# Dividing an attention mask into exact bf16 parts on GpSimd so that bf16 matmuls pick its rows

## The chip, the cores and the metric

The kernel runs on the 8 NeuronCores of one Trainium2 chip. Core 2b + h works on batch element b and returns half h of its tokens; nothing is exchanged between cores. Each core has five engines with a queue of its own: TensorE (PE; its weight loads are listed apart as PEld), VectorE (DVE), ScalarE (ACT), GpSimd (POOL) and SyncE (SP, which here only issues DMAs). Engines run side by side and wait for one another through semaphores. The metric is the device time of the slowest core in microseconds (us).

## The reference, cut to what matters

Two layers over x of 4 x 1024 tokens x 128 features. Layer 0 (called layer one here, as the change does) is a causal attention of 16 heads of 64, followed by a routed block that works on 127 chosen tokens of each batch element; the second layer is another attention of 16 heads of 8 and a mixture of experts. The change touches the first attention, in whose time it puts work, and the routed block:

```python
weights = (x @ router_w)[..., 0] + router_b[0]
topv, topi = jax.lax.top_k(weights, k)              # k = 128
sel_idx = jnp.sort(topi[:, :kc], axis=1)            # kc = 127
x_sel = x[bidx, sel_idx]
m = attention_mask[:, 0]                            # 512 x 512, 0 or -1e9
m_sel = m[bidx[:, :, None], sel_idx[:, :, None], sel_idx[:, None, :]]
hn = rmsnorm(x_sel, ln1)
sc = jnp.einsum('bhqd,bhkd->bhqk', q, kk) / np.sqrt(hd)   # q, kk: rotated projections of hn
a = jax.nn.softmax(sc + m_sel[:, None], axis=-1)
```

The mask is an input, so its values count as any float32 numbers; `m_sel` is its chosen rows and of these the chosen columns.

## The kernel before, in words

**Head pairs.** The first attention works through NP = 8 pairs of heads, n = 0 to 7, in a loop `for n in range(NP): for m in range(NI)` that every engine's program runs in the same order. NI = 12 items m: m = 0 to 3 belong to the first half of the queries (c = 0, key tiles j = 0 to 3), m = 4 to 11 to the second half (c = 1, j = 0 to 7). For an item PE makes the scores of a key tile (`st_item`), ACT takes their exponential for both heads (`exp_item`, L1341), and PE multiplies it with the values (`pv_item`). In its program PE makes the scores of item m+1 ahead of the value product of item m; the scores of item m+1 wait for the exponential of item m, since both use the same two banks. Between them stand the row maxima of this pair and the next (`max_item`, reduced by VectorE at L1632) and the next pair's projections.

**What POOL does there.** The softmax sums need the exponentials of all key tiles added up. The exponentials of j = 0 are written into a sum tile, those of j > 0 into one of three ring buffers (`ring0`, slot in `SLOT`), and POOL adds each of the latter to the sum, two instructions per item, one per head (`add_up`, L606). An exponential that writes a ring slot waits for POOL's second add of the slot's last user. The slots follow each other by three in the order of the items m = 1, 2, 3, 5, 6, ..., 11, so the item m=11 and the item m=1 of the next pair use the same slot. At m = 9 POOL also multiplies an older pair's output by its inverse sums (`normalise`, 1024 columns), in pair 1 it prepares weights of the second layer. In the last pair VectorE takes half of the adds. POOL's queue is strictly in order: what is written behind an add in its program starts behind it.

**The routed block.** VectorE ranks the tokens and writes `pick`, a 0/1 matrix token x slot in 8 tiles; `mask_pick3` is a fourth tile for the mask, made from it. PE gathers the chosen tokens with `pick`. Then, while VectorE normalises and rotates q and k, PE picks the mask's rows: `masks_of(c)` for the four column tiles c sums over four row tiles r the product of a mask tile (the stationary operand) and `picked(r)` (the moving one). Three of the four groups stand ahead of the transposes of q and k, the fourth behind them. ACT copies the result to `mask_rows`; a second set of four matmuls picks the columns; VectorE adds the mask to the scores of 16 heads. `mask_in` is loaded whole at the start. The line L692 is a helper that records nearly all matmuls (`mm`), and in the rows the tile name `room` stands for all parts of one large buffer: sums, ring, outputs, `pick`. `banks` are the accumulators.

The two lines at the core of the picking, before:

```python
for r in range(MC):
    last = mm(side[:, c * P:(c + 1) * P], mask_in[:, r, c * P:(c + 1) * P], picked(r), start=r == 0, stop=r == MC - 1)
```

Of the kernel before, what the change touches and what calls it, by code (L numbers as in the profile page):

```python
# [11 lines left out]
BF16 = mybir.dt.bfloat16  # L12
# [3 lines left out]
P = 128  # L16
# [12 lines left out]
MS = 512  # L29
MC = MS // P  # L30
# [145 lines left out]


SHIFTED_FROM = 2
PT_ON_DVE = 1
ROW_PE = {"contexts": 1, "contexts_T": 2, "wo": 3, "w1": 4, "r2_row": 5, "w2": 6}  # L180
ROW_ACT = {"contexts_T": 1, "w1": 2, "gelu": 3}
# [66 lines left out]
def adaln_kernel(nc, i, out):  # L248
# [7 lines left out]
    with ExitStack() as ctx:  # L256
        def sb(name, shape, dt=F32):
            return ctx.enter_context(nc.sbuf_tensor(name, shape, dt))
# [32 lines left out]
        mask_in = sb("mask_in", [P, MC, MS])  # L291
# [34 lines left out]
        def at(kib, size):  # L326
            return room[:, int(kib * 256):int((kib + size) * 256)]
# [14 lines left out]
        k_diag = at(0, 2).rearrange("p (h s) -> p h s", h=GH)  # L342
        gelu = at(4, 2).rearrange("p (c s) -> p c s", c=FC)
        v_s = at(2, 0.5)
# [5 lines left out]
        pickT = at(44, 4)  # L350
# [37 lines left out]
        ws = sb("ws", [P, 1])  # L388
        mask_pick3 = sb("mask_pick3", [P, SLOTS])
        mask_rows = sb("mask_rows", [P, MC, SLOTS])  # L390
        mask_sel = sb("mask_sel", [P, SLOTS])
        trig_r = sb("trig_r", [P, 2, HD // 2])
        hn = sb("hn", [P, D])
        hnT = sb("hnT", [P, SLOTS])
        qk_s = sb("qk_s", [P, 2, D])
        rot_s = sb("rot_s", [P, 2, D])
        q_sT = sb("q_sT", [P, SLOTS])
        r1 = sb("r1", [P, 1])
# [12 lines left out]
        def v1_columns(j, head):  # L411
# [20 lines left out]
        side = bank[5]  # L432
# [9 lines left out]
                 ln_a rstd_a ln_a1 lna_mm hT_a qk_proj v_proj q_evac k_evac v_evac qb_cast kb_cast s_mm row_max neg_max mrow_mm mrow_evac st_mm expd pv  # L442
                 added0 added o_out den_stored den_loaded inv_den inv_stored inv_loaded o_norm
                 op1_mm x_a rstd_b h_norm w_col w_in_h w_row_mm larger nb_mm pick thr_part thr_mm unpicked h_mod gather_mm xs
                 pick3_mm pick3 pickT_mm pickT hn hnT_mm hnT mask_mm mask_rows msel_mm qkv_mm r1 v_s rot_s qk_sT_mm q_sT k_diag
                 sc_mm sc_max sc_exp pT_mm pT pT_dve row_pe row_act row_dve x_kept sct_mm x_read x_b
                 ln_c ln_c1 lnc_mm hT_c hTq pj_mm v1_mm roped added_rot high rest middle low low1 v1 stack_fills stack_init stack_stored stack_rows stack_mm stack_q
                 s1_mm row_max1 nmax_hl mrow1_mm mrow1 st1_mm expd1 pv1 o1_raw ctx_raw ctx1 x_own
# [4 lines left out]
        def sem(name):  # L453
            return sems[name]
# [142 lines left out]
        def _(pool):  # L597
# [20 lines left out]
            def add_up(n, m):  # L618
                c, j, lo = EXP_ITEMS[m]
                if j:  # L620
                    pool.wait_ge(sem("expd"), NI * n + m + 1)
                    if j == 1:
                        pool.wait_ge(sem("pv"), NI * n + m)
                    elif n != LAST:
                        pool.wait_ge(sem("added"), NA * n + ADDED[m] - 1)
                    sv = p_sum[(2 * n + c) % 3][:, :, lo:]
                    if n == LAST:
                        if j > 1:
                            pool.wait_ge(sem("added0"), NA * n + ADDED[m] - 1)
                        tt(sv[:, 0, :], sv[:, 0, :], ring0[SLOT[m]][:, 0, 0:HALF - lo], ALU.add).then_inc(sem("added0"), 1)  # L630
                        return
                    tt(sv[:, 0, :], sv[:, 0, :], ring0[SLOT[m]][:, 0, 0:HALF - lo], ALU.add).then_inc(sem("added0"), 1)
                    pool.wait_ge(sem("added0"), NA * n + ADDED[m])
                    tt(sv[:, 1, :], sv[:, 1, :], ring0[SLOT[m]][:, 1, 0:HALF - lo], ALU.add).then_inc(sem("added"), 1)
# [6 lines left out]
            def prepare_weights():  # L641
# [7 lines left out]
                pool.wait_ge(sem("const_in"), 32)  # L649
                pool.tensor_copy(cnt[:, :, 3], const("tile")).then_inc(sem("prepared"), 1)  # L650

            for n in range(NP):
                for m in range(NI):
                    add_up(n, m)
                    if m == 9 and 0 < n < LAST:
                        normalise(n - 1)
                    if m == 9 and n == 1:
                        prepare_weights()
# [31 lines left out]
        def _(pe):  # L690
            def mm(dst, lhsT, rhs, start=True, stop=True):
                return pe.matmul(dst, lhsT, rhs, start=start, stop=stop)  # L692
# [14 lines left out]
            for a in range(2):  # L707
                last = mm(bank[0][:, a:a + 1], wmod[:, 0, a * D:(a + 1) * D], silu_c[:, 0:1])
# [246 lines left out]
            for u in range(1, T):  # L955
                for t in range(u):
                    last = mm(bank[2][:, u:u + 1], larger[t][:, (u - t) * P:(u - t + 1) * P], ones_bf[:, 0:1], start=t == 0, stop=t == u - 1)
# [4 lines left out]
            for t in range(T):  # L962
                if t % 4 == 0:
                    pe.wait_ge(sem("pick"), t // 4 + 1)
                last = mm(bank[4][:, 0:D + 1 + HD], pick[:, t, :], h_room[:, t, :], start=t == 0, stop=t == T - 1)
# [3 lines left out]
            for t in range(MC, T):  # L969
                last = mm(bank[7][:, 0:SLOTS], const("last_row"), pick[:, t, :], start=False, stop=t == T - 1)  # L970
# [3 lines left out]
            def picked(c):  # L974
                return pick[:, c, :] if c < MC - 1 else mask_pick3[:, :]

            pe.wait_ge(sem("hn"), 1)
            pe.transpose(bank[2][:, 0:SLOTS], hn[:, :], eye).then_inc(sem("hnT_mm"), 1)
            pe.wait_ge(sem("pick3"), 1)

            def masks_of(c):
                for r in range(MC):
                    last = mm(side[:, c * P:(c + 1) * P], mask_in[:, r, c * P:(c + 1) * P], picked(r), start=r == 0, stop=r == MC - 1)
                return last

            pe.wait_ge(sem("hnT"), 1)
# [10 lines left out]
            for g in range(NG):  # L997
                rows = slice(32 * g, 32 * g + 32)
# [6 lines left out]
                if g == 0:  # L1005
                    pe.wait_ge(sem("mask_rows"), 1)
                    for c in range(MC):
                        last = mm(bank[2][:, 0:SLOTS], mask_rows[:, c, :], picked(c), start=c == 0, stop=c == MC - 1)
# [5 lines left out]
            def values_mix(n):  # L1014
                if n == PT_ON_DVE:
                    pe.wait_ge(sem("pT_dve"), 1)
                else:
                    pe.wait_ge(sem("pT"), n if n > PT_ON_DVE else n + 1)
                for head in range(GH * n, GH * n + GH):
# [39 lines left out]
            for c in range(FC):  # L1059
                last = mm(bank[0][:, c * SLOTS:(c + 1) * SLOTS], w1[:, c * P:(c + 1) * P], hnT[:, :])  # L1060
# [5 lines left out]
            for c in range(FC):  # L1066
                last = mm(bank[1][:, 0:D], gelu[:, c, :], w2[:, c, :], start=c == 0, stop=c == FC - 1)
            last.then_inc(sem("row_pe"), 1)
            pe.wait_ge(sem("row_dve"), ROW_DVE["processed"])
            for c in range(C):  # L1070
                for t in range(4 * c, 4 * c + 4):
                    last = mm(bank[2 + c][:, (t % 4) * P:(t % 4 + 1) * P], pickT[:, t * P:(t + 1) * P], proc[:, :], start=False, stop=t == 4 * c + 3)
# [16 lines left out]
            for c in range(C):  # L1089
                for t in range(4 * c, 4 * c + 4):  # L1090
                    last = mm(bank[4 + c][:, (t % 4) * P:(t % 4 + 1) * P], hT[:, t * P:(t + 1) * P], attn_w[:, 2, :])
# [195 lines left out]
        def _(act):  # L1287
# [110 lines left out]
            for n in range(NG):  # L1398
                act.wait_ge(sem("sc_max"), n + 1)
                if n < SHIFTED_FROM:  # L1400
                    for hh in range(4 * n, 4 * n + 4):
# [110 lines left out]
        def _(dve):  # L1512
# [369 lines left out]
            def masked(n):  # L1882
# [3 lines left out]
                most = dve.tensor_reduce(sc_max[:, heads], sc[:, heads, :], AX, ALU.max, negate=True)  # L1886
                if n < SHIFTED_FROM:
                    most.then_inc(sem("sc_max"), 1)
# [7 lines left out]
            dve.tensor_scalar(unpicked[:, :], w_col[:, :], bank[1][:, 2 * P:2 * P + 1], None, ALU.is_le).then_inc(sem("unpicked"), 1)  # L1896
            dve.wait_ge(sem("pT_mm"), PT_ON_DVE + 1)
            dve.tensor_copy(pT[:, 4 * PT_ON_DVE:4 * PT_ON_DVE + 4, :], bank[4 + PT_ON_DVE].rearrange("p (a s) -> p a s", a=4)).then_inc(sem("pT_dve"), 1)
            for n in range(SHIFTED_FROM, NG):
                heads = slice(4 * n, 4 * n + 4)  # L1900
# [264 lines left out]
```

## Time and profile before

| | |
|---|---|
| median of 3 runs | 513.94 us (513.54 to 514.39) |
| the profiled execution | 512.86 us |
| its span, slowest core (core 3) | 511.1 us |
| spans of the cores | 506.0 to 511.1 us |
| PE busy | 464.1 us (91%) |
| DVE, ACT, POOL busy | 313.4, 231.8, 182.8 us (61, 45, 36%) |
| first attention | about 20 to 310 us |
| routed block | about 310 to 365 us |

The span runs from the first to the last instruction of the program on the core; 1.8 us of the execution's time lie around it. A share of busy time is a mean over stages with different limits, and PE's matmuls are pipelined with modelled ends, so a busy PE isn't a PE at its peak. Which engine sets the time is read from waits: in a row of the timeline the bracket names how long the engine was idle ahead of it and who released it.

### The profile page before, as it was taken

What the parts mean: (1) busy time and instruction counts of PE and PEld (TensorE: products, weight loads), DVE (VectorE), ACT (ScalarE), POOL (GpSimd) and SP (SyncE); (2) the same over time, 40 slices, a digit from 0 to 9 for tenths busy, and PEclk for the clock granted to TensorE, in tenths of its full rate; (3) what the DMA queues carried; (4) which work ended last, traced back from release to release, by engine and by line L of the source; (5) the groups of instructions that cost most, each with busy time, mean ns of one, the idle gap of its engine ahead of it and who ended that gap; (6) DMA issues with size and microseconds to landing.
All of it is one profiled execution on the core that took longest, in us unless ns stands there. A gap on an engine that the chain in (4) does not pass through costs nothing.

```text
span 511.1 us, 9334 instructions; the slowest of 8 cores (506.0 to 511.1 us)
## 1 busy us (share of the span) xinstructions
PE 464.1 (91%) x3644; PEld 219.2 (43%) x3644; DVE 313.4 (61%) x675; ACT 231.8 (45%) x401; POOL 182.8 (36%) x188
## 2 busy tenths in 40 slices
PE   2889999899999999999999998999799888888887
PEld 1434443443444344443446675568441222222225
DVE  5663645855536446354463376764589988888727
ACT  3533343343344443443432211144541888887663
POOL 3034636738829468296391222303016100000000
PEclk9989999999999999999999997997985999999899
DMA  6667101001001010010011000000006300000000
GB/s 152 164 121 248 59 2 39 6 1 43 2 3 44 1 43 1 3 44 1 2 42 42 4 0 1 10 1 1 0 23 181 122 1 2 1 1 1 2 2 21
DMA packets 23763, 18.35 MB, mean 36 GB/s; under 512 B 11884, under 2 KB 19884, under 8 KB 23592
## 3 DMA queue, kind: packets, MB, share of 16 engines
q1 hardware_dynamic: 23720, 17.76, 13.1%
q8 instruction: 29, 0.48, 0.4%
q14 instruction: 14, 0.11, 0.1%
HBM read 14.82 MB, written 2.93 MB: 35 GB/s over the span
## 4 chain that ended last, share of the span: by engine, by line
PE 67%; DVE 13%; ACT 8%; POOL 6%; issue 5%; DMA 1%; SPq 0%; ACTq 0%; POOLq 0%; DVEq 0%
PE banks L692 65%; POOL room L606 6%; DVE pmax L1978 3%; ACT room L1483 3%; ACT room L1289 2%; DVE part_max L1632 2%; ACT room L1341 2%; DVE room L1750 1%; PE banks L696 1%; DMA x<-in_x 1%; PE banks L1190 1%; DVE h L1569 0%; DVE room L1521 0%; DVE stats L1557 0%; DVE stats L1922 0%
## 5 line engine op out<-in xcount | busy, mean ns | idle before, releaser
L692 PE MATMUL banks<-room 50*128 50x256 bf16 (+15 forms) x1418 | 253.8, 428 | 20.3 <-ACT room L1341 4.2
L606 POOL TENSOR_TENSOR room<-room 128x512 f32<-128x512 f32 (+5 forms) x158 | 157.8, 1002 | 176.9 <-PE banks L692 112.5
L692 PEld LDWEIGHTS banks<-room 128*64 128x64 f32 (+5 forms) x1418 | 80.7, 134 | 150.4 <-issue 72.6
L1341 ACT ACTIVATE room<-banks 128x1024 f32<-128x1024 f32 (+1 forms) x96 | 77.9, 811 | 147.5 <-PE banks L692 139.2
L1632 DVE TENSOR_REDUCE part_max<-banks 128x2 f32<-128x1024 f32 (+2 forms) x96 | 91.5, 958 | 75.7 <-PE banks L692 75.5
L1978 DVE TENSOR_REDUCE pmax<-banks 128x2 f32<-128x1024 f32 x64 | 75.0, 1219 | 4.4 <-PE banks L692 4.1
L1483 ACT ACTIVATE room<-banks 128x512 f32<-128x512 f32 x128 | 69.5, 598 | 14.9 <-PE banks L692 12.9
L1289 ACT ACTIVATE room<-banks 128x512 f32<-128x512 f32 (+3 forms) x80 | 45.6, 572 | 44.0 <-PE banks L692 37.1
L692 PE MATMUL banks<-room,v 128*9 128x256 f32 x512 | 40.1, 385 | 1.6 <-ACT room L1289 1.1
L692 PE MATMUL banks<-hT,w_qkv 128*128 128x512 f32 x64 | 32.4, 632 | 0.2 <-ACT hT L1292 0.2
L692 PEld LDWEIGHTS banks<-masks 64*128 64x128 bf16 x512 | 24.5, 95 | 18.2 <-issue 9.1
L692 PE MATMUL banks<-room,ones_bf 64*128 64x512 bf16 (+1 forms) x192 | 32.0, 325 | 0.0
L692 PE MATMUL banks<-masks 64*128 64x128 bf16 (+1 forms) x512 | 32.0, 204 | 0.0
L692 PE MATMUL banks<-idle 128*128 128x512 bf16 x90 | 27.1, 432 | 0.0
L1623 DVE CAST room<-room 128x512 bf16<-128x512 f32 x16 | 6.8, 428 | 27.5 <-ACT room L1289 27.5
L1617 DVE COPY room<-banks 128x512 f32<-128x512 f32 x16 | 11.0, 690 | 11.6 <-PE banks L692 11.6
L692 PE MATMUL banks<-w_out,room 128*128 128x128 f32 x128 | 16.8, 289 | 0.5 <-DVE room L1521 0.5
L692 PEld LDWEIGHTS banks<-w_qkv,hT 128*128 128x128 f32 x128 | 15.0, 191 | 4.6 <-DVE room L1617 4.5
L692 PEld LDWEIGHTS banks<-hT,w_qkv 128*128 128x128 f32 x64 | 11.4, 196 | 12.7 <-issue 12.7
L692 PE MATMUL banks<-w_qkv,hT 128*128 128x128 f32 x128 | 16.7, 282 | 0.0
L692 PEld LDWEIGHTS banks<-w_out,room 128*128 128x128 f32 x128 | 15.5, 199 | 2.3 <-issue 1.3
L692 PEld LDWEIGHTS banks<-room,ones_bf 64*128 64x128 bf16 x192 | 9.9, 95 | 13.8 <-issue 11.5
(291 smaller groups left out, 378.1 us busy)
## 6 DMA issues: line engine op xcount, KB each, us to landing
room<-softmax_inverses SPq DMA_DIRECT2D x14, 256.0 KB, 3.8
room<-k_stack SPq DMA_DIRECT2D x3, 512.0 KB, 6.1
w_qkv<-in_L_attn_w_qkv SPq DMA_DIRECT2D x6, 224.0 KB, 5.1
k_stack<-room SPq DMA_DIRECT2D x6, 192.0 KB
mask_in<-in_attention_mask SPq DMA_DIRECT2D x1, 1024.0 KB, 9.6
rope<-rope_constants SPq DMA_DIRECT2D x1, 1024.0 KB, 9.4
room<-q_stack SPq DMA_DIRECT2D x3, 256.0 KB, 7.7
q_stack<-room SPq DMA_DIRECT2D x6, 96.0 KB
```

The lines of the kernel that those rows point to most:

```text
L606: return pool.tensor_tensor(dst, a, b_, op)
L692: return pe.matmul(dst, lhsT, rhs, start=start, stop=stop)
L696: last = pe.transpose(dst[:, t * P:(t + 1) * P], src[:, t, :], eye)
L1190: last = pe.transpose(dst[:, t * P:(t + 1) * P], o_raw[u % 2][:, t * P:(t + 1) * P], eye)
L1289: return act.activation(dst, src, ACT.Copy)
L1341: act.activation(dst, banks[1][:, :, lo:HALF], ACT.Exp, scale=SCALE0).then_inc(sem("expd"), 1)
L1483: act.activation(ring1[n % RING1], bank[ST1_BANK[n % 3]], ACT.Exp, scale=SCALE).then_inc(sem("expd1"), 1)
L1617: dve.tensor_copy(kT[n % 2][:, half_cols(c)], bank[projection_bank(n, 1, c)]).then_inc(sem("k_evac"), 1)
L1623: dve.tensor_copy(q_bf[:, half_cols(c)], qT[n % 2][:, half_cols(c)]).then_inc(sem("qb_cast"), 1)
L1632: dve.reduce_max(part_max[:, :, t, c], banks[max_pair(n, m)][:, :, 0:w], AX).then_inc(sem("row_max"), 1)
L1750: dve.tensor_scalar(larger[t][:, first - t * P:last - t * P], w_row[:, first:last], w_col[:, t:t + 1], None, ALU.is_gt, ALU.add, accum_out ...
L1978: dve.reduce_max(pmax1[:, :, g, QT * (u % 4) + t, c], banks[(0, 3)[USE1["max", m] % 2]][:, :, :], AX).then_inc(sem("row_max1"), 1)
```

## The change

The mask is divided on POOL into parts that bf16 holds exactly. The upper 16 bits of a float32 number are a bf16 number; `upper_halves` views them at every second 16-bit element. One division of a row tile r copies the upper halves of what is left of the mask into `mask_parts`, waits for that copy, and subtracts it from what is left, in place. Two divisions leave a third part that is itself its upper half. With four row tiles this makes eight divisions, sixteen POOL instructions of 512 columns. They stand in the head pairs n = 2 to 5, one row tile per pair, behind the adds of m = 3 (first part) and of m = 6 (second part).

In the routed block each float32 matmul of `masks_of` becomes three bf16 ones, on the two parts and on the upper halves of what is left, with the upper halves of `picked(r)` (0 or 1, exact) as moving operand: 48 matmuls in place of 16. PE gets a wait for all divisions ahead of the transpose of `hn`.

```diff
+MASK_PARTS_AT = {3: 0, 6: 1}
+def upper_halves(a):
+    return a.bitcast(BF16)[:, 1::2]
...
+        mask_parts = sb("mask_parts", [P, 2, MC, MS], BF16)
...
+            def part_of_mask(r, part):
+                left = mask_in[:, r, :]
+                link(pool.tensor_copy(mask_parts[:, part, r, :], upper_halves(left)))
+                tt(left, left, mask_parts[:, part, r, :], ALU.subtract).then_inc(sem("mask_parts"), 1)
+
             for n in range(NP):
                 for m in range(NI):
                     add_up(n, m)
+                    if m in MASK_PARTS_AT and 1 < n < 2 + MC:
+                        part_of_mask(n - 2, MASK_PARTS_AT[m])
                     if m == 9 and 0 < n < LAST:
                         normalise(n - 1)
...
+            pe.wait_ge(sem("mask_parts"), 2 * MC)
             pe.wait_ge(sem("hn"), 1)
...
             def masks_of(c):
+                cols = slice(c * P, (c + 1) * P)
                 for r in range(MC):
-                    last = mm(side[:, c * P:(c + 1) * P], mask_in[:, r, c * P:(c + 1) * P], picked(r), start=r == 0, stop=r == MC - 1)
+                    for part in range(3):
+                        rows = mask_parts[:, part, r, cols] if part < 2 else upper_halves(mask_in[:, r, cols])
+                        last = mm(side[:, cols], rows, upper_halves(picked(r)), start=(r, part) == (0, 0), stop=(r, part) == (MC - 1, 2))
                 return last
```

POOL's queue in pair 2, second half of the queries, before: the adds of m = 5, 6 and 7 (`pv` and `expd` come from PE and ACT, `added0` and `added` from POOL itself).

```order
L606 TENSOR_TENSOR room<-room 128x512 [waits pv,expd]
L606 TENSOR_TENSOR room<-room 128x512 [waits added0]
L606 TENSOR_TENSOR room<-room 128x512 [waits added,expd]
L606 TENSOR_TENSOR room<-room 128x512 [waits added0]
L606 TENSOR_TENSOR room<-room 128x512 [waits added,expd]
L606 TENSOR_TENSOR room<-room 128x512 [waits added0]
```

The same stretch of POOL's queue now, with the division of m = 3 ahead of it (two short adds of m = 3 come first) and the division of m = 6 in it (`pool_chain` is the wait for the copy).

```order
L615 TENSOR_TENSOR room<-room 128x128 [waits added,expd]
L615 TENSOR_TENSOR room<-room 128x128 [waits added0]
L664 COPY mask_parts<-mask_in 128x512
L615 TENSOR_TENSOR mask_in<-mask_in,mask_parts 128x512 [waits pool_chain]
L615 TENSOR_TENSOR room<-room 128x512 [waits pv,expd]
L615 TENSOR_TENSOR room<-room 128x512 [waits added0]
L615 TENSOR_TENSOR room<-room 128x512 [waits added,expd]
L615 TENSOR_TENSOR room<-room 128x512 [waits added0]
L664 COPY mask_parts<-mask_in 128x512
L615 TENSOR_TENSOR mask_in<-mask_in,mask_parts 128x512 [waits pool_chain]
L615 TENSOR_TENSOR room<-room 128x512 [waits added,expd]
L615 TENSOR_TENSOR room<-room 128x512 [waits added0]
```

The adds of m = 7 and all that POOL does behind them now stand behind a copy and a subtraction.

PE's queue in the routed block before, from the third group of mask matmuls to the first scores (`L993` and `L994` transpose k and q).

```order
L692 MATMUL banks<-room,mask_in 128x128 x3
L692 MATMUL banks<-mask_pick,mask_in 128x128
L993 MATMUL banks<-consts,qk_s 128x128 [waits rot_s]
L994 MATMUL banks<-consts,qk_s 128x128
L692 MATMUL banks<-room,mask_in 128x128 x3
L692 MATMUL banks<-mask_pick,mask_in 128x128
L692 MATMUL banks<-room,q_sT 128x512 [waits q_sT,k_diag,xs]
```

And now, from the transposes on:

```order
L1014 MATMUL banks<-consts,qk_s 128x128 [waits rot_s]
L1015 MATMUL banks<-consts,qk_s 128x128
L709 MATMUL banks<-room,mask_parts 128x128 x2
L709 MATMUL banks<-room,mask_in 128x128
L709 MATMUL banks<-room,mask_parts 128x128 x2
L709 MATMUL banks<-room,mask_in 128x128
L709 MATMUL banks<-room,mask_parts 128x128 x2
L709 MATMUL banks<-room,mask_in 128x128
L709 MATMUL banks<-mask_pick,mask_parts 128x128 x2
L709 MATMUL banks<-mask_pick,mask_in 128x128
L709 MATMUL banks<-room,q_sT 128x512 [waits q_sT,k_diag,xs]
```

A group has twelve matmuls where it had four; the order of groups, transposes and scores is the same.

## Rows read from the trace of the kernel before

**Rows 1.** The page: busy time by engine, and the chain that ended last.

```profile
PE 464.1 (91%) x3644; PEld 219.2 (43%) x3644; DVE 313.4 (61%) x675; ACT 231.8 (45%) x401; POOL 182.8 (36%) x188
...
PE 67%; DVE 13%; ACT 8%; POOL 6%; issue 5%; DMA 1%; SPq 0%; ACTq 0%; POOLq 0%; DVEq 0%
```

**Rows 2.** POOL's timeline: start, duration, operation, count [idle before, releaser].

```profile
116.44 18.02 POOL L606 TENSOR_TENSOR room<-room 128x512 f32<-128x512 f32 x15 [8.95 <-PE banks L692]
...
126.05 1.27 POOL L606 TENSOR_TENSOR room<-room 128x512 f32<-128x512 f32 x1
...
127.47 1.01 POOL L606 TENSOR_TENSOR room<-room 128x384 f32<-128x384 f32 x1
...
128.55 1.00 POOL L606 TENSOR_TENSOR room<-room 128x384 f32<-128x384 f32 x1
...
129.50 2.35 POOL L606 TENSOR_TENSOR room<-room 128x1024 f32<-128x1024 f32 x1
...
149.78 18.01 POOL L606 TENSOR_TENSOR room<-room 128x512 f32<-128x512 f32 x15 [9.32 <-PE banks L692]
...
216.74 4.03 POOL L606 TENSOR_TENSOR room<-room 128x512 f32<-128x512 f32 x3 [9.63 <-PE banks L692]
```

**Rows 3.** ACT's timeline (exponentials), then its waits: total, times, longest.

```profile
129.31 0.38 ACT L1341 ACTIVATE room<-banks 128x256 f32<-128x256 f32 x1
...
134.58 0.81 ACT L1341 ACTIVATE room<-banks 128x768 f32<-128x768 f32 x1 [1.62 <-POOL room L606]
...
179.99 1.02 ACT L1341 ACTIVATE room<-banks 128x1024 f32<-128x1024 f32 x1 [2.53 <-PE banks L692]
...
213.33 1.02 ACT L1341 ACTIVATE room<-banks 128x1024 f32<-128x1024 f32 x1 [2.54 <-PE banks L692]
...
246.97 1.02 ACT L1341 ACTIVATE room<-banks 128x1024 f32<-128x1024 f32 x1 [2.53 <-PE banks L692]
...
ACT room L1341 <- POOL room L606: 8.2, 5, 1.9
```

**Rows 4.** The chain that ended last, in order of time: start, duration, what.

```profile
135.44 16.59 PE banks L692 x105
```

**Rows 5.** POOL's groups by shape: count, busy us, mean ns of one, idle before.

```profile
L606 POOL TENSOR_TENSOR room<-room 128x512 f32<-128x512 f32 x60 | 76.2, 1270 | 89.9 <-PE banks L692 75.5 <-ACT room L1341 9.5
...
L606 POOL TENSOR_TENSOR room<-room 128x512 bf16<-128x512 f32 x2 | 2.3, 1155 | 30.4 <-ACT room L1289 30.4
...
L679 POOL TENSOR_SCALAR x_own<-x,half_pick 128x512 f32<-128x512 f32 x1 | 1.6, 1558 | 0.0
...
L616 POOL MEMSET idle<- 128x512 bf16 x1 | 0.5, 524 | 0.0
...
L648 POOL COPY qk_rot_w<-attn_w 128x96 f32<-128x96 f32 x1 | 0.3, 296 | 0.1
...
L650 POOL COPY cnt<-consts 128x8 f32<-128x8 f32 x1 | 0.2, 197 | 0.1
```

**Rows 6.** Timelines of PE and DVE: bf16 turns of the maxima, then the routed block.

```profile
128.31 0.40 PE L692 MATMUL banks<-eye_bf,max_cols 128*128 128x128 bf16 x4
...
332.64 0.83 PE L692 MATMUL banks<-room,mask_in 128*128 128x128 f32 x6
...
336.53 1.12 PE L692 MATMUL banks<-room,q_sT 32*128 32x512 f32 x2
...
334.01 0.49 DVE L1521 TENSOR_TENSOR qk_s<-qk_s,rot_s 128x128 f32<-128x128 f32 x2
...
335.63 0.69 DVE L1521 TENSOR_TENSOR room<-banks,consts 128x512 f32<-128x512 f32 x1 [1.13 <-PE banks L993]
```

**Rows 7.** Stretches: length, busy us of PE, PEld, DVE, ACT, POOL; granted clock.

```profile
366.38:369.78 3.40, 1.91 (x11) 1.18 (x11) 1.70 (x7) 3.05 (x6) 0.00 (x0) 1.00 0.00 0
369.78:373.20 3.42, 3.42 (x6) 1.36 (x5) 2.21 (x3) 0.04 (x1) 0.00 (x0) 0.50 0.00 0
92.50:95.90 3.40, 2.40 (x26) 1.57 (x28) 2.83 (x6) 1.19 (x2) 3.33 (x3) 1.00 0.00 0
```

More of the change, by code:

```diff
@@ L444, in adaln_kernel @@
                  op1_mm x_a rstd_b h_norm w_col w_in_h w_row_mm larger nb_mm pick thr_part thr_mm unpicked h_mod gather_mm xs
-                 pick3_mm pick3 pickT_mm pickT hn hnT_mm hnT mask_mm mask_rows msel_mm qkv_mm r1 v_s rot_s qk_sT_mm q_sT k_diag
+                 pick3_mm pick3 pickT_mm pickT hn hnT_mm hnT mask_parts mask_mm mask_rows msel_mm qkv_mm r1 v_s rot_s qk_sT_mm q_sT k_diag
                  sc_mm sc_max sc_exp pT_mm pT pT_dve row_pe row_act row_dve x_kept sct_mm x_read x_b
```

## The prediction

> **What bounds the kernel now.** I read the page's chain of work that ended last first: TensorE (PE) holds 67% of the span, GpSimd (POOL) 6% [rows 1]. POOL is busy 36% of the whole, which looks like ample room for sixteen more instructions. But a share of the span is a mean, so I read POOL's own timeline in the stage where the change puts them, the head pairs n = 2 to 5 of layer one.
>
> There POOL works in two bursts per pair. The second begins when the item at step m=5 is ready and runs as one row of 15 instructions over 18.02 us without a break: eight adds of 512 columns, two of 384, the normalisation of 1024, two of 256 and two of 128. Then it makes the short first burst of the next pair and is idle 9.32 us [rows 2]. So POOL is full in one half of a pair and free in a piece of the other.
>
> Next, who waits for the end of the full half. ACT's exponential at step m=1 of the next pair writes the ring buffer that the last add (m=11) reads. In pair 3 it starts at 134.58 after an idle time of 1.62 us, and its releaser is POOL, not PE. Pairs 4, 5 and 6 have the same; over the trace ACT waits for POOL's adds five times, 8.2 us in all [rows 3]. This exponential ends at 135.39, and the chain goes on with PE at 135.44: PE was waiting for it, and then has 16.59 us of work with no wait [rows 4]. **POOL's second burst therefore has no slack left at its end: it already sets PE's restart at m=1.**
>
> The trace holds a small natural experiment. In pair 5 POOL's second burst starts after 9.63 us of idleness instead of 9.32, that is 0.31 us late, although the exponential at m=5 kept its place. From m=5 of pair 4 to m=5 of pair 5 ACT needs 213.33 - 179.99 = 33.34 us; from pair 5 to pair 6 it needs 246.97 - 213.33 = 33.64 [rows 2, 3]. POOL late by 0.31 us made the pair longer by 0.30: delay of this burst passes to the time one to one.
>
> **Part by part: the divisions at m=3.** Four of the eight calls (a copy and a subtraction each) stand behind the add of m=3. There POOL is about to idle 9.32 us; the pair needs about 1.9 us, so I cost them at nothing. If that gap were shorter than 1.9 us, each would cost the difference.
>
> **The divisions at m=6.** The other four stand between the adds of m=6 and m=7, inside the row of 15. Their price: the copy of 512 columns is not in this trace. Copies of 96 and of 8 columns took 296 and 197 ns, 1.125 ns a column, which gives 197 + 504 x 1.125 = 764 ns. Bounds are a POOL memset of 512 columns, 524 ns, and a product with a scalar column of 512, 1558 ns; I take 0.76, since the copies are the same operation. The subtraction (float32 minus bf16, 512 columns) took 1155 ns where the result was bf16; the same size in float32 throughout took 1270. I take 1.16, the row with the same inputs [rows 5]. Between a step's second add and the next item POOL leaves 127.47 - 127.32 = 0.15 us, between two dependent instructions 0.07, and and an instruction that waits for nothing unfinished, as the normalisation, starts 0.05 before its forerunner ends (129.50 against 129.55); I take the same behind the division [rows 2]. A division thus adds 0.76 + 0.07 + 1.16 = 1.99 us of work and changes the gap of 0.15 into two of -0.05, so it delays what follows by 1.99 - 0.25 = 1.74 us.
>
> What is queued behind it: the adds of m=7 to m=11 and the normalisation. The exponentials of m=9 to m=11 also wait for older adds through the three-slot ring. The one of m=11 needs the add of m=8, which ended at 126.05 + 1.27 = 127.32 and would end at 129.06, still before that exponential's start at 129.31 [rows 2, 3]. So nothing inside the pair moves, and the whole 1.74 us arrives at m=1 of the next pair: **4 x 1.74 = 7.0 us**, bounds 4 x 1.50 = 6.0 (copy 0.52) and 4 x 2.65 = 10.6 (copy 1.56, subtraction 1.27).
>
> The copy has also a price by a page. The Trainium skill, GPSIMD Engine Reference, section "Elementwise — side-by-side cycle accounting", puts a one-input body at about 1.03 cycles an element on a 1.2 GHz engine. As an estimate from that page, 512 columns are 0.44 us; on the 0.19 us that the shortest copy shows, 0.63, and the four delays would be 6.4 us instead of 7.0. No row here shows a copy of that size.
>
> **The mask matmuls.** Before, 16 float32 matmuls of 128 x 128 leave 32 records, 0.83 us for six of which the last takes 0.275: one starts each 0.111 us, 3.6 us in all. Bf16 matmuls with fresh 128-column weights stand in the trace as the four that turn the maxima: 0.40 us for four, the last 0.22, one each 0.06; at 0.056 the 48 new ones take 2.7 us. The first three groups save 36 x 0.056 against 24 x 0.111, 0.65 us: the transposes of q and k then fall at 334.7, which their inputs allow (VectorE done 334.01 + 0.49 = 334.50), and the head mask product of VectorE ends at 336.32 - 0.65 = 335.67. The fourth group saves 0.2 more, so the scores start near 335.7 instead of 336.53, and the mask's path moves with them [rows 6]. I take **-0.8 us**, bounds -0.9 (all of it) and +1.8 (bf16 operands read at every second element go no faster than one record in 0.111: 48 x 0.111 = 5.4). PE's added wait for the divisions stands ahead of the transpose of the normalised rows; the last division lies a pair after m=6 of pair 5, some 100 us earlier, so it costs nothing.
>
> The Trainium skill has a rule against this part: TensorE: Matmul & The Clock Gate, "Back-to-back issue gap", gives about 81 ns for each pair of weight load and matmul of 128 columns in a stream. As an estimate from that page 48 pairs take 3.9 us, 0.3 more than before, and the gain would be a loss; the rows show 56 to 60 ns for such a stream of four.
>
> **The clock.** A delay of 1.74 us is idleness of PE. From 366.38 to 369.78 us PE was idle 3.40 - 1.91 = 1.49 us, and the granted clock then fell to 0.50 for 3.42 us; from 92.50 to 95.90 it was idle 1.00 us, and the clock stayed at 1.00 [rows 7]. The new waits are longer than the first of these. In 3.4 us at half clock a PE that sets the time loses 1.7 us. I take this for two of the four waits, **+3.4 us**, bounds 0 and 4 x 1.7 = 6.8.
>
> **The sum.** The profiled execution took 512.86 us, of which 511.1 is its span and 1.8 lies around it. 512.86 + 7.0 + 3.4 - 0.8 = 522.5. That run is 1.08 us under the median of the three shown, 513.94, so for a median I write 513.94 + 9.6 = **523.5 us**.
>
> **Rivals.**
> - *The delay without the clock.* PE keeps full speed after the waits: 513.94 + 7.0 - 0.8 = 520.1. For it: the waits lie amid dense work, unlike the stretch at 366 us. Against it: each is longer than the idleness there. 0.27.
> - *No slower: the delay is absorbed.* If POOL's last add of a pair ended at least 1.74 us before ACT asks for its buffer, the divisions at m=6 would be free like those at m=3, and the mask matmuls' gain would stand alone: 513.94 - 0.8 = 513.1. It decides at the exponential of m=1. Against it: that exponential already waits for POOL, and the natural experiment passed 0.30 of 0.31 us on. For it: only the low share of POOL over the span. 0.08, most of which is too small to be told from no change.
> - *The mask rows get no cheaper.* The three bf16 products read every second element and take a record's 0.111 us each: +1.8 in place of -0.8, so 523.5 + 2.6 = 526.1. Nothing in this trace streams such operands. 0.08. The 81 ns of the skill's TensorE page would lie between, at 513.94 + 7.0 + 3.4 + 0.3 = 524.6.
> - *Dear copy.* POOL reads every second bf16 element slowly, the copy costs 1.56, and all four waits lower the clock: 513.94 + 10.6 + 6.8 - 0.8 = 530.5. 0.07.
>
> My forecast has 0.50.
>
> **How the numbers follow.** The lower end is the delay alone at its lower bound with the full gain, 513.94 + 6.0 - 0.9 = 519.0. The upper end takes in the third rival and a third fall of the clock, 526.1 + 1.7 = 527.8, rounded to 528. Outside lie the absorbed delay (0.08) and the dear copy (0.07). A measurement of this kernel can tell about 0.2%, 1.0 us, from no change. Slower by more: all but the absorbed delay, 0.92. Within: 0.06 of its 0.08. Faster: 0.02, if the mask rows gained a little over 1.0 us.
>
> **What would show it.** Right: four exponentials at m=1 (pairs 3 to 6) idle about 3.4 us with POOL as releaser; POOL's row behind m=5 about 19.8 us instead of 18.0; m=5 to m=5 near 35.1 us or, with the clock, 36.8; half-clock stretches right behind some of these waits; the copies near 0.76 us and the subtractions near 1.16; the divisions at m=3 inside POOL's idle time; 48 mask records about 0.056 us apart. Wrong: these exponentials released by PE after as short an idle time as now, which would mean that POOL's burst had slack that I missed; copies far from 0.76; or mask records 0.08 to 0.11 us apart.

## The result, and the profile after

The two executions of the changed kernel that the comparison rests on took 523.18 and 521.35 us, against 513.54 to 514.39 us before: a ratio of **1.0161, 95% interval [1.013, 1.0192]**, some 8.3 us more. Two further executions of the changed kernel (536.77 and 540.53 us) and one of the kernel before (521.68 us) ran in a slower state of the chip and are left out. The profiled execution is the one of 523.18 us, its span 521.4 us on core 3, 513.1 to 521.4 us over the cores.

The page of the changed kernel answers to [rows 1]: busy time by engine, the granted clock over the span, and the chain that ended last, by engine and by line.

```profile
PE 464.7 (89%) x3660; PEld 219.0 (42%) x3660; DVE 316.6 (61%) x675; ACT 231.7 (44%) x401; POOL 196.4 (38%) x204
...
PEclk9999999999999999899999898898987999999999
...
PE 59%; POOL 13%; DVE 12%; ACT 8%; issue 6%; DMA 1%; SPq 0%; POOLq 0%; ACTq 0%; DVEq 0%
PE banks L709 57%; POOL room L615 11%; ACT room L1504 3%; DVE pmax L1999 3%; ACT room L1310 2%; DVE part_max L1653 2%; ACT room L1362 1%; DMA x<-in_x 1%; DVE room L1771 1%; POOL mask_in L615 1%; PE banks L713 1%; PE banks L1211 1%; DVE h L1590 0%; DVE room L1542 0%; POOL mask_parts L664 0%
```

POOL is still busy only 38% of the span, yet its share of the chain went from 6 to 13%, and the subtractions and copies of the division now stand in the chain by name. Nearly all of it is the older adds (L615, 11%): the new work pushed the adds onto the path and is itself a small part of it.

POOL's timeline in pair 2 answers to the first rows of [rows 2]: the division of m = 3, then the second burst.

```profile
108.82 0.61 POOL L664 COPY mask_parts<-mask_in 128x512 bf16<-128x512 bf16 x1
109.51 1.16 POOL L615 TENSOR_TENSOR mask_in<-mask_in,mask_parts 128x512 f32<-128x512 f32 x1
117.83 5.37 POOL L615 TENSOR_TENSOR room<-room 128x512 f32<-128x512 f32 x4 [7.16 <-PE banks L709]
123.14 0.67 POOL L664 COPY mask_parts<-mask_in 128x512 bf16<-128x512 bf16 x1
123.90 1.16 POOL L615 TENSOR_TENSOR mask_in<-mask_in,mask_parts 128x512 f32<-128x512 f32 x1
125.01 12.51 POOL L615 TENSOR_TENSOR room<-room 128x512 f32<-128x512 f32 x11
```

The division of m = 3 leaves 7.16 us of idleness behind it, so it is hidden. The one of m = 6 stands in the middle of the burst, which now runs from 117.83 to 137.52: 19.69 us in place of 18.02. All sixteen new instructions by shape, as in [rows 5] (count, busy us, mean ns of one, idle before):

```profile
L615 POOL TENSOR_TENSOR mask_in<-mask_in,mask_parts 128x512 f32<-128x512 f32 x8 | 9.2, 1156 | 0.6
L664 POOL COPY mask_parts<-mask_in 128x512 bf16<-128x512 bf16 x8 | 4.9, 618 | 0.0
```

ACT's timeline, as in [rows 3]: the exponentials of m = 1 in pairs 3, 4, 5 and 6, with those of m = 5 in pairs 3, 4, 5 between them, then ACT's waits for POOL (total, times, longest).

```profile
137.64 0.81 ACT L1362 ACTIVATE room<-banks 128x768 f32<-128x768 f32 x1 [3.29 <-POOL room L615]
...
149.72 1.02 ACT L1362 ACTIVATE room<-banks 128x1024 f32<-128x1024 f32 x1 [2.53 <-PE banks L709]
...
172.57 0.81 ACT L1362 ACTIVATE room<-banks 128x768 f32<-128x768 f32 x1 [3.22 <-POOL room L615]
...
184.66 1.02 ACT L1362 ACTIVATE room<-banks 128x1024 f32<-128x1024 f32 x1 [2.54 <-PE banks L709]
...
207.78 0.81 ACT L1362 ACTIVATE room<-banks 128x768 f32<-128x768 f32 x1 [3.50 <-POOL room L615]
...
221.45 1.02 ACT L1362 ACTIVATE room<-banks 128x1024 f32<-128x1024 f32 x1 [2.53 <-PE banks L709]
...
244.30 0.81 ACT L1362 ACTIVATE room<-banks 128x768 f32<-128x768 f32 x1 [3.22 <-POOL room L615]
...
ACT room L1362 <- POOL room L615: 14.8, 5, 3.5
```

The four waits grew from 1.6 to 1.9 us to between 3.2 and 3.5 us, all released by POOL, and the total from 8.2 to 14.8 us. From m = 5 to m = 5 a pair now takes 184.66 - 149.72 = 34.94 us where it took 33.34; from pair 4 to pair 5 it is 221.45 - 184.66 = 36.79.

The chain in order of time says the same as [rows 4] did, with a later start: POOL's last add, the exponential, PE.

```profile
137.07 0.46 POOL room L615
...
137.64 0.82 ACT room L1362
...
138.50 14.20 PE banks L709 x90
```

About 0.3 of the 1.85 us between the two pair lengths is a longer wait, 3.50 us in place of 3.22: in pair 4 POOL pauses once inside its burst, for 0.43 us at 206.68, as it began 0.31 us late once before the change. The windows view shows where the rest comes from (length, busy us of PE, PEld, DVE, ACT, POOL; then the granted clock). For pairs 3 and 6 the rows are the 3.4 us that end with the wait and the 3.4 us behind it; for pair 5 they are the 3.4 us ahead of the place where the clock falls, 1.0 us behind PE's restart, and the 3.4 us behind that place.

```profile
135.10:138.50 3.40, 1.69 (x14) 0.43 (x10) 1.25 (x2) 0.81 (x1) 2.12 (x4) 1.00 0.00 0
138.50:141.90 3.40, 3.40 (x38) 1.57 (x38) 1.42 (x2) 0.97 (x2) 3.07 (x4) 1.00 0.00 0
...
206.20:209.60 3.40, 1.48 (x18) 0.69 (x16) 0.79 (x1) 0.83 (x2) 1.89 (x4) 1.00 0.01 2
...
209.60:213.00 3.40, 3.40 (x18) 0.54 (x14) 1.42 (x2) 0.58 (x1) 2.51 (x4) 0.50 0.00 0
...
241.70:245.10 3.40, 1.82 (x16) 0.43 (x10) 1.39 (x2) 0.80 (x1) 2.19 (x4) 1.00 0.00 0
245.10:248.50 3.40, 3.33 (x38) 1.53 (x38) 1.42 (x2) 0.92 (x3) 3.01 (x4) 1.00 0.00 0
```

On core 3 only the wait of pair 5, the longest, is followed by a stretch at 0.50 of the full clock, that is 1.2 GHz. This stretch is there on all eight cores, between 207.6 and 213.3 us; one core (0) has a second one at 138.2.

In the routed block, PE's and DVE's timelines answer to [rows 6]. The first three mask products (one row tile) and two of the next, the first transpose, and the scores; then VectorE's rotation and the head mask product.

```profile
344.19 0.28 PE L709 MATMUL banks<-room,mask_parts 128*128 128x128 bf16 x2
344.31 0.22 PE L709 MATMUL banks<-room,mask_in 128*128 128x128 bf16 x1
344.37 0.28 PE L709 MATMUL banks<-room,mask_parts 128*128 128x128 bf16 x2
...
346.26 0.27 PE L1014 MATMUL banks<-consts,qk_s 128*128 128x128 f32 x1
...
347.36 1.09 PE L709 MATMUL banks<-room,q_sT 32*128 32x512 f32 x2
...
345.57 0.49 DVE L1542 TENSOR_TENSOR qk_s<-qk_s,rot_s 128x128 f32<-128x128 f32 x2
...
346.57 0.69 DVE L1542 TENSOR_TENSOR room<-banks,consts 128x512 f32<-128x512 f32 x1 [0.51 <-PE banks L1014]
```

From 344.19 to the transpose at 346.26 stand 36 records, 2.07 / 36 = 0.057 us each. VectorE normalises the chosen tokens at 341.76; ACT copies `mask_rows` 5.60 us later, where it was 6.42 us before: 0.82 us less.

Core 3 against core 3, stage by stage, by the starts of four instructions:

| stage | before | after | change |
|---|---|---|---|
| to the exponential m = 5 of pair 2 | 113.3 | 114.7 | +1.4 |
| from there to m = 0 of pair 7 | 152.38 | 160.27 | +7.89 |
| from there to the normalised tokens `hn` | 64.50 | 66.77 | +2.27 |
| from there to the end | 180.9 | 179.6 | -1.3 |

The second row is the change's place, and on all eight cores it is 160.2 to 161.9 after, 152.3 to 152.4 before. The first and third differ as much between the cores of one execution; the third holds a half-clock stretch at 294.9 us that two of the eight cores have.

### The profile page after: what moved, and what is told of

Its sections match the earlier page's. It is cut to its first block, busy times and chain, and to the rows that moved or that the text cites. A ratio compares the mean times of both kernels' runs of the same rounds, so it can differ in the third digit from the quotient of the medians.

```text
span 521.4 us, 9383 instructions; the slowest of 8 cores (513.1 to 521.4 us)
## 1 busy us (share of the span) xinstructions
PE 464.7 (89%) x3660; PEld 219.0 (42%) x3660; DVE 316.6 (61%) x675; ACT 231.7 (44%) x401; POOL 196.4 (38%) x204
## 4 chain that ended last, share of the span: by engine, by line
PE 59%; POOL 13%; DVE 12%; ACT 8%; issue 6%; DMA 1%; SPq 0%; POOLq 0%; ACTq 0%; DVEq 0%
PE banks L709 57%; POOL room L615 11%; ACT room L1504 3%; DVE pmax L1999 3%; ACT room L1310 2%; DVE part_max L1653 2%; ACT room L1362 1%; DMA x<-in_x 1%; DVE room L1771 1%; POOL mask_in L615 1%; PE banks L713 1%; PE banks L1211 1%; DVE h L1590 0%; DVE room L1542 0%; POOL mask_parts L664 0%
## 5 line engine op out<-in xcount | busy, mean ns | idle before, releaser
L615 POOL TENSOR_TENSOR room<-room 128x512 f32<-128x512 f32 (+5 forms) x158 | 157.8, 1001 | 173.8 <-PE banks L709 103.0
L709 PEld LDWEIGHTS banks<-room 128*64 128x64 f32 (+5 forms) x1418 | 80.9, 134 | 158.7 <-issue 72.5
L709 PE MATMUL banks<-hT,w_qkv 128*128 128x512 f32 x64 | 33.6, 653 | 0.2 <-ACT hT L1313 0.2
L709 PE MATMUL banks<-masks 64*128 64x64 bf16 (+1 forms) x512 | 31.7, 203 | 0.0
L1644 DVE CAST room<-room 128x512 bf16<-128x512 f32 x16 | 8.8, 556 | 28.3 <-ACT room L1310 27.9
```

The source lines that it names most:

```text
L615: return pool.tensor_tensor(dst, a, b_, op)
L1644: dve.tensor_copy(q_bf[:, half_cols(c)], qT[n % 2][:, half_cols(c)]).then_inc(sem("qb_cast"), 1)
```

## The experiments

The theory: POOL's second burst is full and the exponential of m = 1 waits for its end, so a division costs its own length there and nothing elsewhere; the clock adds to it. The rivals: POOL's work itself, wherever it stands; the bf16 matmuls; something else at that place.

**Both divisions behind m = 3.** The same work in the other half of the pair.

```diff
-MASK_PARTS_AT = {3: 0, 6: 1}
+MASK_PARTS_AT = {3: (0, 1)}
...
-                    if m in MASK_PARTS_AT and 1 < n < 2 + MC:
-                        part_of_mask(n - 2, MASK_PARTS_AT[m])
+                    for part in MASK_PARTS_AT.get(m, ()) if 1 < n < 2 + MC else ():
+                        if part:
+                            pool.wait_ge(sem("mask_parts"), 2 * (n - 2) + part)
+                        part_of_mask(n - 2, part)
```

> Both divisions of a row tile stand behind the adds of m=3, none behind m=6; the bf16 picks stay. Theory (the cost is the place in POOL's second burst): the divisions take 2 x 1.85 = 3.7 us of an idle time of 9.3, the burst is back at 18.0 us, the exponentials at m=1 wait about 1.6 us again, no clock falls between 130 and 245 us, and only the gain of the bf16 picks is left: 513.9 - 0.8 = 513.1 us. Rival one (sixteen more POOL instructions cost wherever they stand, by contention or by POOL's total): about 522, as the change. Rival two (the picks gain nothing at the end): 513.9.

Measured: 514.33 us, ratio 0.9998 [0.9982, 1.0014]. The waits are back at 1.6 to 1.9 us, the stage of the pairs at 152.2 to 152.3, and no core has a half-clock stretch in it. POOL's timeline of pair 2:

```profile
108.81 0.61 POOL L664 COPY mask_parts<-mask_in 128x512 bf16<-128x512 bf16 x1
109.50 1.16 POOL L615 TENSOR_TENSOR mask_in<-mask_in,mask_parts 128x512 f32<-128x512 f32 x1
110.72 0.69 POOL L664 COPY mask_parts<-mask_in 128x512 bf16<-128x512 bf16 x1
111.49 1.22 POOL L615 TENSOR_TENSOR mask_in<-mask_in,mask_parts 128x512 f32<-128x512 f32 x1
117.82 18.03 POOL L615 TENSOR_TENSOR room<-room 128x512 f32<-128x512 f32 x15 [5.12 <-PE banks L711]
```

All four instructions lie ahead of 5.12 us of idleness, and the burst takes its 18.03 us again. The whole loss is a matter of place, not of amount.

**Float32 matmuls beside the divisions.** The divisions stay, the matmuls read what is left of the mask in float32. The two bf16 parts are left out of the sum.

```diff
-                    for part in range(3):
-                        rows = mask_parts[:, part, r, cols] if part < 2 else upper_halves(mask_in[:, r, cols])
-                        last = mm(side[:, cols], rows, upper_halves(picked(r)), start=(r, part) == (0, 0), stop=(r, part) == (MC - 1, 2))
+                    last = mm(side[:, cols], mask_in[:, r, cols], picked(r), start=r == 0, stop=r == MC - 1)
```

> The divisions stay as in the change, at m=3 and m=6, but the mask rows are picked by 16 float32 matmuls on what is left of the mask (the scores get this remainder in place of the mask). Theory: the head pairs cost what they cost in the change, the routed block loses its gain of 0.8: 522.3 + 0.8 = 523.1 us; the exponentials at m=1 wait 3.2 to 3.5 us. Rival (the loss sits in the 48 bf16 matmuls or in the wait ahead of them): about 514.

Measured: 522.9 us, ratio 1.0156 [1.0134, 1.0179]. `hn` to `mask_rows` is 6.42 us again, and the waits are those of the change. So the divisions make the whole loss, and the bf16 matmuls' gain of 0.82 us in their stage isn't seen in the time of the slowest core. Three cores (4, 5 and 6) had no half-clock stretch at 208 us; their pairs took 158.7 us, those of the other five 160.3. That prices one stretch at 1.55 us.

**The dose doubled.** `MASK_PARTS_AT = {6: (0, 1)}`, with the loop of the first experiment.

> Both divisions of a row tile stand behind the adds of m=6, none behind m=3: the delay in the burst is doubled with the same total work. Theory: the burst lasts 18.0 + 3.5 = 21.5 us, the exponentials at m=1 wait 1.6 + 3.5 = 5.1 us (part of it may show earlier, at m=10 and m=11), four pairs are 14.0 us longer, two to four falls of the clock add 3.2 to 6.4: 513.9 + 14.0 - 0.8 + 3.2 to 6.4 = 530 to 534 us. Rival (the same POOL work costs the same wherever it stands): 522.

Measured: 534.36 to 536.88 us, ratio 1.0401 [1.0366, 1.0436], beyond what was expected. POOL's timeline of pair 2, and ACT's waits for POOL:

```profile
123.53 0.68 POOL L664 COPY mask_parts<-mask_in 128x512 bf16<-128x512 bf16 x1
124.29 1.16 POOL L615 TENSOR_TENSOR mask_in<-mask_in,mask_parts 128x512 f32<-128x512 f32 x1
125.51 0.61 POOL L664 COPY mask_parts<-mask_in 128x512 bf16<-128x512 bf16 x1
126.20 1.15 POOL L615 TENSOR_TENSOR mask_in<-mask_in,mask_parts 128x512 f32<-128x512 f32 x1
127.31 12.54 POOL L615 TENSOR_TENSOR room<-room 128x512 f32<-128x512 f32 x11
...
ACT room L1364 <- POOL room L615: 33.4, 13, 4.4
```

Two divisions take 127.31 - 123.53 = 3.78 us, one took 125.01 - 123.14 = 1.87: the second has no gap of 0.15 us to use up. The four double delays are 4 x (1.67 + 1.91) = 14.3 us. ACT waits for POOL 13 times instead of five: the longest wait is 4.4 us, since part of the delay already shows at the last items of the pair. What was underestimated is the clock: the cores have two to six times 3.4 us at half clock in this stage, and their pairs take 169.5 us (two) to 175.5 us (six), 1.5 us for each.

**PE kept busy in the waits.** Seven matmuls on an unused tile ahead of the scores of m = 2 in pairs 3 to 6 (`read_out` waits until their bank has been read).

```diff
                     pv_item(n, m)
+                    if m == 0 and 2 < n < 3 + MC:
+                        read_out(pe, SIDE_ORDER[SIDE[f"den{n - 1}"] - 1])
+                        stay_busy(7, side)
```

> The change, with seven matmuls on zeros of 0.216 us each on PE ahead of the scores of m=2 in pairs 3 to 6, so that PE works through most of the new wait. Theory (about 1.6 us of the loss are a stretch at half clock that the waits bring on): the delay of 4 x 1.6 us stays, no half clock between 130 and 245 us, 522.3 - 1.6 = 520.7 us. Rival (the fall of the clock there has another cause, or costs nothing): 522.3, half clock behind pair 5's wait as in the change.

Measured: 519.55 us, ratio 1.0089 [1.0069, 1.0109]. The waits for POOL are the same, 14.7 us in all, and the idle matmuls lie inside them (PE's timeline, then the window of pair 5's wait and the one behind it, on core 5):

```profile
135.62 1.69 PE L709 MATMUL banks<-idle 128*128 128x512 bf16 x7
...
206.20:209.60 3.40, 3.09 (x30) 1.36 (x31) 0.77 (x1) 1.41 (x2) 2.32 (x3) 1.00 0.01 2
209.60:213.00 3.40, 3.40 (x29) 1.48 (x29) 0.65 (x2) 1.46 (x3) 2.85 (x6) 1.00 0.03 7
```

No core falls to half clock from 130 to 245 us, and the pairs take 158.65 to 158.77 us on every core: 1.55 us less than with one stretch, 6.3 us more than before. So the delay alone is 6.3 us, and the clock is a term of its own that PE's idleness brings. Against the float32 run of the same series the time fell by 3.35 us; the 1.8 us beyond the 1.55 aren't in the pairs. Behind them the three slowest cores of the float32 run, and two of the changed kernel, have a half-clock stretch at 293 to 295 us, and one core here.

**The second division behind m = 11.** `MASK_PARTS_AT = {3: 0, 11: 1}`, run in two series.

> The first division stays behind the adds of m=3, the second stands behind the adds of m=11, so at the end of POOL's second burst instead of inside it. Theory (only what stands ahead of the last add of a burst delays PE): the exponentials at m=1 wait about 1.6 us as before; POOL's 1.8 us run into its idle time of 1.1 us there and delay the short adds of m=1 to m=3 by about 0.7 us, for which nobody waits before m=5; time as with both at m=3, 513.1 to 514.3 us. Rival (a division costs wherever POOL's adds are near): about 520.

> The changed kernel with its second divisions behind the adds of m=11 instead of m=6, once more, beside the two kernels with the late normalisation. Theory: nothing waits for a division there, so the waits at m=1 stay at 1.6 us and the pairs near 152.0 us; with the 0.8 us of the mask matmuls the ratio is 0.996 to 0.999. Rival: the earlier ratio of 0.9965 was luck of the executions, then this one is 0.999 to 1.001.

Measured: ratios 0.9965 [0.995, 0.9979] and 0.9973 [0.9963, 0.9982]; the pairs take 151.9 to 152.1 us. POOL's timeline of pair 2 in the second series:

```profile
118.35 18.03 POOL L615 TENSOR_TENSOR room<-room 128x512 f32<-128x512 f32 x15 [7.16 <-PE banks L709]
136.32 0.61 POOL L664 COPY mask_parts<-mask_in 128x512 bf16<-128x512 bf16 x1
```

Behind the last add of the burst the division is free as well, though it delays the first adds of the next pair. These ratios are 1.8 and 1.4 us less than the kernel before takes, and the pairs account for about 0.4 of that; no run separates where the rest comes from.

**The matmuls without the delay.** Both divisions behind m = 3, with float32 matmuls as above: the first experiment without its bf16 matmuls.

> Both divisions behind m=3, the mask rows picked by 16 float32 matmuls on what is left of the mask (the scores get this remainder in place of the mask). Theory: the divisions cost nothing there and the picks gain nothing: 513.9 us, as the kernel before; the way from the normalised rows to the mask rows' copy 6.42 us as before instead of 5.60. Rival (the bf16 picks bring nothing to the end): the same time as with the bf16 picks.

Measured: ratio 0.9997 [0.9984, 1.0009], against 0.9998 with the bf16 matmuls. The 0.82 us are gone from the stage here (6.42 us), and the time is the same.

**The normalisation moved.** If the queue ahead of the last add is what counts, the normalisation of 2.35 us at m = 9 may leave it too.

```diff
-                    if m == 9 and 0 < n < LAST:
+                    if m == NI - 1 and 0 < n < LAST:
                         normalise(n - 1)
```

With both divisions behind m = 3, in two series; then in the kernel before, without any of the change:

> Both divisions behind m=3, and the normalisation of the older pair moved from m=9 to behind the adds of m=11, out of the second burst, which is then 18.0 - 2.1 = 15.9 us. Theory (POOL's burst set PE's restart at m=1 already before the change): the exponentials at m=1 are released by PE after about 1.25 us, each of pairs 3 to 6 is 0.1 to 0.4 us shorter, 0.8 us in all; with the bf16 picks' 0.8 us 513.9 - 1.6 = 512.3 us. Rival (the burst had slack and the wait of 1.6 us cost nothing): as with both at m=3 alone, 513.1 to 514.3.

> Both divisions at m=3, normalisation behind m=11, bf16 mask matmuls, once more. It differs from the kernel before with the late normalisation by the change alone (divisions at m=3, bf16 matmuls). If the mask matmuls' 0.8 us reaches the end, this one is 0.8 us (0.15%) below that one; if the second half of the block gives it back, the two are within 0.1% of each other.

> The kernel before, float32 mask matmuls and no division, with one edit: the normalisation stands behind the adds of m=11 instead of m=9. If the gain of the version with both divisions at m=3 and the late normalisation came from the normalisation, this one shows the same: the waits at m=1 fall from 1.6 to 1.25 us, the pairs from 152.3 to about 151.6 us, and the ratio is near 0.9975 to 0.9985. If that gain came from the bf16 mask matmuls and the normalisation adds nothing, the ratio is 1.000 and the pairs stay at 152.3.

Measured: 0.9974 [0.9961, 0.9986] and 0.9968 [0.9957, 0.9979] with the change; 0.9975 [0.9961, 0.999] in the kernel before. In all three the waits at m = 1 are 1.25 us, released by PE, and the pairs take 151.5 to 151.6 us. The gain is the normalisation's; what the change adds to it is within the intervals.

**The change as it is, with the normalisation moved.** This takes away only what stood between the divisions and the wait.

> The change as it is, second divisions behind m=6, with the normalisation moved behind the adds of m=11. Theory: what the divisions cost is only their place ahead of the add of m=11 on a full queue. With the normalisation (2.35 us) behind that add, the add of m=11 ends 2.35 - 1.60 = 0.75 us earlier than in the kernel before, although the divisions stand where they stood: the waits at m=1 fall to 1.25 us, released by PE, the pairs to 151.6 us, no half clock from 130 to 245 us, ratio 0.996 to 0.998. Rival: the divisions cost something else at that place too (the ring inside the pair, VectorE slowed beside them): the pairs stay above 153 us and the ratio above 1.001.

Measured: 512.69 us, ratio **0.9967 [0.9954, 0.9979]**. POOL's timeline of pair 2, and the exponential of m = 1 in pair 3:

```profile
118.22 5.37 POOL L615 TENSOR_TENSOR room<-room 128x512 f32<-128x512 f32 x4 [7.16 <-PE banks L709]
123.53 0.68 POOL L664 COPY mask_parts<-mask_in 128x512 bf16<-128x512 bf16 x1
124.29 1.16 POOL L615 TENSOR_TENSOR mask_in<-mask_in,mask_parts 128x512 f32<-128x512 f32 x1
125.41 13.65 POOL L615 TENSOR_TENSOR room<-room 128x512 f32<-128x512 f32 x12
...
136.00 0.81 ACT L1362 ACTIVATE room<-banks 128x768 f32<-128x768 f32 x1 [1.25 <-PE banks L709]
```

The divisions stand where the change put them and run as long, and the loss is gone: the pairs take 151.63 us, with no half-clock stretch, and this version is faster than both kernels, by 0.33% than the kernel before. Only the order on a full queue was at stake.

## Why the prediction came out as it did

- **Which wait ends last: as forecast.** Four exponentials at m = 1 wait 3.2 to 3.5 us for POOL where about 3.4 was written down, and the delay passes to the pairs one to one (burst of pair 2 + 1.67 us, pair + 1.66; the next pair + 1.62). The first, third and last experiments show that place and not amount decides.
- **The divisions at m = 3: hidden, as forecast**, with 7.16 us to spare.
- **The divisions at m = 6: a little too dear.** 7.0 us were forecast, the pairs without the clock show 6.3. The mis-sized term is the copy: 0.618 us on the mean in place of 0.76. The line through the copies of 8 and 96 columns was too steep for 512. The subtraction (1.156 for 1.16) and the gaps held. The estimate from the Trainium skill's GPSIMD Engine Reference (section "Elementwise — side-by-side cycle accounting"), 0.63 us and 6.4 in all, was the better one; the trace agrees with it.
- **The clock: the step that failed in its parts.** Two of four waits were to bring a half-clock stretch, 1.7 us each. One did on seven cores, two on core 0, at 1.55 us each. The yardstick was at fault: [rows 7] had a fall behind 1.49 us of idleness in a stretch, and here the waits of pairs 3 and 6 had 3.40 - 1.69 = 1.71 and 1.58 us in theirs and kept the clock, while the one of pair 5 had 1.92 and lost it; and on cores 4 to 6 of the float32 run the same wait of 3.5 us in pair 5 brought no fall. That the total came near is in part luck: 9.6 us were forecast, the terms as measured give 6.3 + 1.55 - 0.8 = 7.05, and the change took 8.3 (6.7 to 9.9 by the interval, so the last 1.2 us may be scatter). In the profiled execution a stretch at 294.9 us on the slowest core adds to the time. Whether the change causes that one is open: the kernel before has one on core 5 at 287.1 us, and five cores have it in the first experiment, whose time isn't longer.
- **The mask matmuls: right in their stage, not in the total.** 0.057 us a record and 0.82 us saved were forecast as 0.056 and 0.8, and reading every second bf16 element costs PE nothing. The Trainium skill's page TensorE: Matmul & The Clock Gate (section "Back-to-back issue gap"), with 81 ns a pair, doesn't hold for this stream. But three pairs of kernels with and without the bf16 matmuls (1.0161 and 1.0156, 0.9998 and 0.9997, 0.9968 and 0.9975) differ by less than their intervals, about 0.15%, which is as much as the 0.8 us would be. The traces show why it is hard to see. Some 20 us on, at ACT's copy `o_sT` of the block's attention output, most of it is left: 21.2 us behind the normalised tokens with float32 matmuls, 20.5 to 20.6 with bf16, each on cores whose clock had hardly or not yet fallen. From there on each core has half-clock stretches of its own number and place, and from the tokens to the end the cores of one execution differ by 4.6 us before (176.3 to 180.9) and 4.8 after (174.8 to 179.6). Whether the gain reaches the end isn't settled.
- **The rivals.** The delay without the clock (520.1) is what the kernel with the busy PE shows, 519.55. An absorbed delay is what moving the normalisation makes, 512.69. The dear copy and the picks that are no cheaper are excluded by their rows.

## What to carry to other kernels

An engine that is busy 38% of the span can be full in the one stretch that counts: look for a row of its instructions without an idle bracket, and for who waits for its last one. New work costs its full length inside such a row and nothing behind its last awaited instruction; and work already in the row that nobody there waits for, as the normalisation, may be moved behind it first. A wait on TensorE costs more than its length where the clock falls behind it, so count the two apart, and don't expect every wait of one kind to bring a fall.

## What was not expected of the hardware

**VectorE's casts wait for GpSimd's subtraction.** The casts of the pair's values to bf16 took 0.43 us each before; with a division of m = 3 beside them the mean of the same sixteen rose by 30%. It is 621 ns with both divisions at m = 3, in a kernel no slower than before, and 427 with both at m = 6. The grouped lines of before and after:

```profile
L1623 DVE CAST room<-room 128x512 bf16<-128x512 f32 x16 | 6.8, 428 | 27.5 <-ACT room L1289 27.5
```

```profile
L1644 DVE CAST room<-room 128x512 bf16<-128x512 f32 x16 | 8.8, 556 | 28.3 <-ACT room L1310 27.9 <-issue 0.4
...
109.73 1.23 DVE L1644 CAST room<-room 128x512 bf16<-128x512 f32 x1 [2.63 <-ACT room L1310]
```

The second row of after is one of them in the timeline: it starts at 109.73, while POOL subtracts from 109.51 to 110.67, and ends at 110.96, 0.29 us behind the subtraction; in pair 3 a cast from 144.73 to 145.58 stands beside a subtraction that ends at 145.30. The Trainium skill's page SBUF — State Buffer, section "SBUF: two separate sides", says that the two engines share a pair of ports, which a GpSimd instruction or one of certain kinds of VectorE holds to its end while the other waits; the rows agree. It cost no time here: VectorE next waits for PE, 1.10 us where that was 1.37. But in the prediction a division beside idle time of POOL was costed at nothing without a look at VectorE's row.

**The price of idleness on PE isn't even.** With waits of 4.1 to 4.4 us the cores of one execution have between two and six times 3.4 us at half clock, though all run the same program in the same order; with waits of 3.2 to 3.5 they have none, one or two.
